# Cross attention and top-1 experts: four tiles in work per TensorE step, M held twice, splits in chunks

## What was changed

Only the second part changes.

- M has two sets of split buffers, chosen by the parity of the batch. The four chunks of the next batch's M are split at steps 1 (chunk 0), 2 (chunks 1 and 2) and 3 (chunk 3) of the batch, the low parts all by GpSimd (before: two by VectorE, two by GpSimd, all in the last step). Only for batch 0 does VectorE still make two.
- V*Wo is split in four chunks (before: two halves), each as soon as its part of the last product with the old one is done; GpSimd makes the low parts of three, VectorE of one.
- A third transpose bank; "attended" and "made" share one PSUM bank. In a step TensorE now makes both transposes first, then scores, attended, gate, hid, and made last. VectorE chooses the expert and masks "hid" at the end of the same step in which hid is made (before: at the start of the next).
- The expert weights are loaded into the raw buffer of V*Wo, after batch 0's V*Wo has been split, and split in the first step.

```diff
-        m_hi, m_lo = (sb(f"m_{n}", [P, MW], F32R) for n in ("hi", "lo"))
+        m_hi, m_lo = ([sb(f"m{p}_{n}", [P, MW], F32R) for p in range(2)] for n in ("hi", "lo"))
...
-        turn = [pb(f"turn{n}") for n in range(2)]
+        turn = [pb(f"turn{n}") for n in range(3)]
         score = pb("score", (P, 2, 512))
-        attended, hid, made, gate = pb("attended"), pb("hid"), pb("made"), pb("gate")
-        we_loaded, we_hi_ready, we_lo_ready = sem("we_loaded"), sem("we_hi_ready"), sem("we_lo_ready")
+        summed = pb("summed")
+        hid, gate = pb("hid"), pb("gate")
...
+        M_BESIDE = ((), (0,), (1, 2), (3,))
+        VW_POOL, VW_DVE = (0, 2, 3), (1,)
...
+            sp.wait_ge(vw_lo_by_pool, len(VW_POOL))
+            sp.wait_ge(vw_lo_by_dve, len(VW_DVE))
+            sp.dma_start(vw_raw[:, :].rearrange("p (k w) -> p k w", k=KT), w_experts).then_inc(we_loaded, 16)
...
+            def step(b, t, par):
+                done, far = neighbour(b, t, -1), neighbour(b, t, 2)
+                new_vw = t == 0 and is_tile(b) and not (isinstance(b, int) and b == 0)
+                if far:
+                    deviation(2, far[2])
+                if is_tile(b) and is_tile(b + 1):
+                    for c in M_BESIDE[t]:
+                        m_low(b + 1, c, 1 - par)
+                if new_vw:
+                    vw_low(b, 0)
                 if is_tile(b):
                     n = b * TT + t
                     pool.wait_ge(scale_ready, n + 1)
                     nc.gpsimd.tensor_tensor(probs[:, :, :], probs[:, :, :], row_scale[:, :].unsqueeze(2).to_broadcast([P, XH, S]),
                                             ALU.mult).then_inc(probs_ready, 1)
-                if last_scored:
-                    m_low(b + 1, 2)
                 if done:
                     deviation(3, done[2])
-                if ahead:
-                    deviation(2, ahead[2])
-                if t == 0 and is_tile(b) and not (isinstance(b, int) and b == 0):
-                    vw_low(b)
+                if new_vw:
+                    vw_low(b, 2)
+                    vw_low(b, 3)
+                if isinstance(b, int) and b == 0 and t == 0:
+                    we_low(0)
+                    we_low(2)
...
-            m_low(0, 0)
-            m_low(0, 2)
             deviation(2, 0)
+            m_low(0, 0, 0)
             deviation(2, 1)
-            vw_low(0)
-            pool.wait_ge(we_hi_ready, 1)
-            nc.gpsimd.tensor_tensor(wg[:, :, 1, :], wg_raw[:, :, :], raw(wg[:, :, 0, :]), ALU.subtract).then_inc(we_lo_ready, 1)
-            for k in range(KT):
-                pool.wait_ge(we_hi_ready, k + 2)
-                nc.gpsimd.tensor_tensor(we_lo[:, k, :], we_raw[:, k, :], raw(we_hi[:, k, :]), ALU.subtract).then_inc(we_lo_ready, 1)
+            m_low(0, 2, 0)
+            for c in VW_POOL:
+                vw_low(0, c)
...
+            def split_m(b, c, par):
+                if c == 0 and not (isinstance(b, int) and b == 0):
+                    act.wait_ge(m_loaded, b * 16)
+                    if not (isinstance(b, int) and b == 1):
+                        act.wait_ge(score_full, (b - 1) * TT)
+                nc.scalar.activation(m_hi[par][:, chunk(c)], m_raw[:, chunk(c)], ACT.Copy).then_inc(m_hi_ready, 1)
+            def split_vw(b, c):
+                if c == 0:
+                    act.wait_ge(vw_loaded, b * 16 + 16)
+                if not (isinstance(b, int) and b == 0):
+                    act.wait_ge(attended_full, (b * TT - 1) * CHUNKS + c + 1)
+                nc.scalar.activation(vw_hi[:, chunk(c)], vw_raw[:, chunk(c)], ACT.Copy).then_inc(vw_hi_ready, 1)
...
+                if is_tile(b) and is_tile(b + 1):
+                    for c in M_BESIDE[t]:
+                        split_m(b + 1, c, 1 - par)
+                if new_vw:
+                    split_vw(b, 0)
...
+                if start:
+                    act.wait_ge(we_loaded, 16)
+                    for k in range(KT):
+                        nc.scalar.activation(we_hi[:, k, :], vw_raw[:, chunk(k)], ACT.Copy).then_inc(we_hi_ready, 1)
...
+                if made_tile:
+                    low(flat(ht_lo), turn[1][:, :], flat(ht_hi), ht_hi_ready, made_tile[2] + 1, ht_ready)
                 if ahead and not start:
                     low(flat(xt2_lo), turn[0][:, :], flat(xt2_hi), xt2_hi_ready, ahead[2] + 1, xt2_ready)
-                if last_scored:
-                    m_low(b + 1, 3)
                 if far:
-                    layernorm2_moments(far)
+                    normalise(2, x1[:, far[1], :], far[2])
                 if done:
                     normalise(3, x2[:, done[1], :], done[2])
-                if far:
-                    normalise(2, x1[:, far[1], :], far[2])
+                if t == 0 and here is not None and not start:
+                    vw_low(b, VW_DVE[0])
+                if start:
+                    we_low(1)
+                    we_low(3)
+                if gated:
+                    _, gt, n = gated
+                    choose_expert(n, gt)
+                    dve.wait_ge(hid_full, n + 1)
+                    nc.vector.tensor_tensor(hidden[:, :].rearrange("p (e r) -> p e r", e=E),
+                                            hid[:, :].rearrange("p (e r) -> p e r", e=E),
+                                            gate_one[:, :].unsqueeze(2).to_broadcast([P, E, R]), ALU.mult).then_inc(hidden_ready, 1)
                 if made_tile:
                     _, mt, n = made_tile
                     dve.wait_ge(made_full, n + 1)
-                    nc.vector.scalar_tensor_tensor(x2[:, mt, :], made[:, :], gate_scale[:, mt:mt + 1], x2[:, mt, :],
+                    nc.vector.scalar_tensor_tensor(x2[:, mt, :], summed[:, :], gate_scale[:, mt:mt + 1], x2[:, mt, :],
                                                    ALU.mult, ALU.add).then_inc(out_ready, 1)
-                if t == 0 and here is not None and not start:
-                    vw_low(b)
-            m_low(0, 1)
-            m_low(0, 3)
             for n in range(2):
                 layernorm2_moments((0, n, n))
                 normalise(2, x1[:, n, :], n)
                 if n == 0:
+                    m_low(1)
                     low(flat(xt2_lo), turn[0][:, :], flat(xt2_hi), xt2_hi_ready, 1, xt2_ready)
+            m_low(3)
...
                 if done:
                     n = done[2]
+                    if here is not None:
+                        pe.wait_ge(xt2_ready, n + 2)
                     for half in range(2):
-                        if half == 0:
-                            pe.wait_ge(xt2_ready, n + 2) if here is not None else None
-                        elif made_tile is not None and neighbour(b, t, -4) is not None:
-                            pe.wait_ge(ht_ready, n - 2)
                         transpose_tile(turn[half], lambda k: probs[:, :, :].rearrange("p h s -> p (h s)")[:, (half * 4 + k) * P:(half * 4 + k + 1) * P],
                                        4, probs_ready, n + 1, pt_full)
-                if here is not None and not second:
-                    make_scores(b, t, here)
-                if isinstance(here, int) and here == 0:
-                    turn_ahead(ahead)
                 if gated:
+                    transpose_tile(turn[2], lambda k: ln[3][4][:, k * P:(k + 1) * P], KT, xn_ready[3], gated[2] + 1, xt3_full)
+                if here is not None and not (start or second):
+                    make_scores(b, t, here, par)
+                if done:
+                    db, dt_, n = done
+                    pe.wait_ge(pt_ready, n * 2 + 2)
+                    if before:
+                        pe.wait_ge(out_ready, before[2] + 1)
+                    for g in range(PAIRS):
+                        c, first = divmod(g, PAIRS // CHUNKS)
+                        if dt_ == 0 and first == 0:
+                            if c in VW_DVE:
+                                pe.wait_ge(vw_lo_by_dve, db * len(VW_DVE) + VW_DVE.index(c) + 1)
+                            else:
+                                pe.wait_ge(vw_lo_by_pool, db * len(VW_POOL) + VW_POOL.index(c) + 1)
+                        last = product(nc, summed[:, :], [p[:, g, :] for p in (pt_hi, pt_lo)],
+                                       [w[:, g * D:(g + 1) * D] for w in (vw_hi, vw_lo)], g == 0, g == PAIRS - 1)
+                        if first == PAIRS // CHUNKS - 1:
+                            last.then_inc(attended_full, 1)
+                if made_tile:
+                    transpose_tile(turn[1], lambda k: hidden[:, k * P:(k + 1) * P], KT, hidden_ready, made_tile[2] + 1, ht_full)
+                if ahead:
...
                     turn_ahead(ahead)
-                if made_tile:
-                    n = made_tile[2]
-                    pe.wait_ge(ht_ready, n + 1)
-                    if not (isinstance(n, int) and n == 0):
-                        pe.wait_ge(out_ready, n)
-                    for k in range(KT):
```

(142 more changed lines are left out.)

126 lines of the change are left out of this document (67 added, 59 removed).

## The computation

```python
x = x + attn(_layernorm(x), ...)                      # 16 heads of 32, causal
x = x + xattn(_layernorm(x), ctx, mask, Wq, Wk, Wv, Wo)
x = x + ffn(_layernorm(x), A, Bw, Wg)

# xattn: 16 query heads, 8 key/value heads of 128, 64 context rows
q = text @ Wq; k = ctx @ Wk; v = ctx @ Wv             # k, v repeated for 2 query heads each
attn = softmax(where(mask, q @ k.T / sqrt(128), -inf))
out = (attn @ v) @ Wo

# ffn: top-1 of 8 experts of rank 64
prob = softmax(x @ Wg.T); gate = argmax(prob)
h = (x @ A.T) * one_hot(gate)                          # 8 experts side by side: 512 columns
y = (h @ Bw.T) * 4.0 * prob[gate]
```

## Baseline

| | |
|---|---|
| timed runs | 1720.44, 1721.91, 3871.68 us; median 1721.91 us |
| span of the profiled execution | 1720.1 us |
| TensorE matmul busy | 1570.6 us (91%) |
| VectorE busy | 1271.6 us (74%) |
| ScalarE busy | 837.5 us (49%) |
| GpSimd busy | 369.6 us (21%) |
| from 1000 us to 1720 us: TensorE, VectorE, ScalarE, GpSimd busy | 656.51, 562.32, 198.47, 196.95 us |

### Profiler output for the unedited kernel

One profiled execution on the slowest core, in us unless ns is written; L12 is line 12 of the kernel. 1 busy time (PEld: TensorE's weight loads), 2 busy tenths in 40 slices (PEclk: granted clock), 3 DMA queues, 4 the chain that ended last, 5 costly groups with the idle time before them and its releaser, 6 DMA issues. The chain is left out here.

```text
span 1720.1 us, 30317 instructions
## 1 busy us (share of the span) xinstructions
PE 1570.6 (91%) x10720; PEld 1288.7 (75%) x10720; DVE 1271.6 (74%) x2429; ACT 837.5 (49%) x1976; POOL 369.6 (21%) x329
## 2 busy tenths in 40 slices
PE   7886989999999999999999758999999999999996
PEld 5665778778787877878787636877878787878785
DVE  4354687777878778787777857979797979797963
ACT  4443577676776767676676721323232322222220
POOL 2240111021110212111021142313132323232310
PEclk9998999999999999999999978999999999999998
DMA  9998443433434324333432341222212222122000
GB/s 317 330 295 249 89 109 75 99 93 93 116 68 126 74 66 120 89 97 74 110 79 70 111 197 62 74 74 74 73 73 73 73 73 73 73 73 79 19 19 19
DMA packets 75155, 178.52 MB, mean 104 GB/s; under 512 B 9392, under 2 KB 9520, under 8 KB 71344
## 3 DMA queue, kind: packets, MB, share of 16 engines
q1 hardware_dynamic: 75056, 177.07, 34.9%
HBM read 76.37 MB, written 50.33 MB: 74 GB/s over the span
## 5 line engine op out<-in xcount | busy, mean ns | idle before, releaser
L772 DVE TENSOR_REDUCE a_neg_max<-a_score 128x1 f32<-128x384 f32 (+3 forms) x352 | 224.2, 637 | 119.7 <-PE a_score L887 119.0
L676 ACT ACTIVATE a_probs<-a_score,a_neg_max 128x384 f32<-128x384 f32 (+3 forms) x512 | 267.1, 529 | 86.6 <-DVE a_neg_max L772 49.6
L779 DVE TENSOR_TENSOR a_pt_lo<-a_turned,a_pt_hi 128x512 f16<-128x512 f32 (+1 forms) x352 | 223.1, 634 | 12.1 <-ACT a_pt_hi L685 10.6
L896 PE MATMUL a_turned<-ident,a_probs 128*128 128x128 f32 x1280 | 210.7, 283 | 21.6 <-ACT a_probs L676 21.4
L685 ACT ACTIVATE a_pt_hi<-a_turned 128x512 f16<-128x512 f32 (+1 forms) x352 | 197.0, 560 | 64.6 <-PE a_turned L896 64.2
L622 POOL TENSOR_TENSOR a_y<-a_y_sum,a_y_rec 128x128 f32<-128x128 f32 x128 | 51.1, 399 | 661.4 <-DVE a_y_sum L793 661.4
L885 PE MATMUL a_score<-a_stack 96*128 96x384 f32 (+3 forms) x512 | 182.4, 393 | 1.3 <-DMA a_stack<-a_qk 1.3
L916 PE MATMUL a_out_y<-a_v,a_pt_hi 128*128 128x96 bf16 x1280 | 142.5, 209 | 20.8 <-DVE a_pt_lo L779 20.2
L916 PEld LDWEIGHTS a_out_y<-a_v,a_pt_hi 128*128 128x128 f16 x1280 | 98.8, 98 | 81.6 <-issue 44.1
L896 PEld LDWEIGHTS a_turned<-ident,a_probs 128*128 128x128 f32 x1280 | 134.6, 141 | 24.4 <-ACT a_probs L676 24.1
L1133 POOL TENSOR_TENSOR b_probs<-b_probs,b_row_scale 128x1024 f32<-128x1024 f32 x32 | 61.0, 1905 | 361.9 <-DVE b_row_scale L1333 361.9
(11 more groups left out here) (177 smaller groups left out, 4171.3 us busy)
## 6 DMA issues: line engine op xcount, KB each, us to landing
a_stack<-a_qk SPq DMA_DIRECT2D x384, 128.0 KB, 2.4
m_dram<-c_m_out SPq DMA_DIRECT2D x8, 2048.0 KB, 13.2
vw_dram<-shared SPq DMA_DIRECT2D x32, 512.0 KB, 8.4
shared<-m_dram SPq DMA_DIRECT2D x8, 2048.0 KB, 8.1
b_vw_raw<-vw_dram SPq DMA_DIRECT2D x8, 2048.0 KB, 8.4
c_w_raw<-w_group_dram SPq DMA_DIRECT2D x7, 1280.0 KB, 11.2
x_in<-x_dram SPq DMA_DIRECT2D x8, 1024.0 KB, 5.4
a_x_res<-x_dram SPq DMA_DIRECT2D x8, 1024.0 KB, 7.7
```

Of the source, the lines that this page charges most:

```text
L676: ins = nc.scalar.activation(probs[:, n % 2, k * width:(k + 1) * width], score[n % 2][:, k * width:(k + 1) * width], ACT.Exp, bias=neg_max ...
L772: nc.vector.tensor_reduce(neg_max[:, c:c + k], score[n % 2][:, 0:k * width].rearrange("p (h s) -> p h s", h=k), AX, ALU.max, negate=True). ...
L779: nc.vector.tensor_tensor(pt_lo[:, n % 2, 0:width], turned[n % 2][:, 0:width], pt_hi[:, n % 2, 0:width], ALU.subtract).then_inc(pt_ready, 1)
L896: last = nc.tensor.transpose(turned[n % 2][:, c * P:(c + 1) * P], probs[:, n % 2, c * P:(c + 1) * P], ident[:, :])
```

## Measured

Change in run time: -1.8%.

The changed kernel took 1689.1 us (1687.8 to 1691.7), 0.982 of the time before (1721.2 us), with an interval of 0.981 to 0.984: 32 us less, clear of the noise but under 2%. The forecast was 1690.

The account below looks back on a forecast made before the run. The prediction took TensorE to set the pace, with only gaps to win: 22 us at batch boundaries, 6 at the end and 3 at the start sum to 31 us, so about 1690 us, range 1674 to 1712.

Parts of the forecast that it names:

- TensorE sets the pace: In the part that changes, TensorE was taken as the limit, its matmuls busy 656.5 of 720 us.
- its busy time stays as it is and only gaps can be won: In the part that changes, the change takes none of TensorE's matmuls away, so only gaps between them can shrink.
- the loss at a boundary as measured (4.9 us): Between batches: two batches take 83.0 us each, four ordinary tiles 78.1 us; seven such losses are 34 us.
- Boundaries, 22 us: Between batches: about 5.5 us of VectorE freed, 1.7 us of loss kept, so a gain of 7 x 3.2 = 22 us.
- VectorE has only half a microsecond to spare per step: In each step the new order leaves VectorE about half a microsecond free, by a count of its instructions.
- 1.7 us still lost per boundary, as GpSimd's chunks slow VectorE: Between batches: GpSimd gets the chunks and VectorE slows while it works, so 1.7 us of loss stays at each.
- End, 6 us: After the last hid: the other made product fills the 4.7 us gap, earlier steps shorten a little; 6 us won.
- Start, 3 us won: At the second part's start: layer norm comes ahead of M's low parts, expert weights come later; 3 us net gain.

## Looking back

### Why the prediction was right, and where it was wrong

**The main cause of the gain is the new order of the step, on TensorE and VectorE together: it takes away TensorE's wait for the masked hid at every batch boundary.** These are the kernels compared; the last five are the changed one with parts put back. The last column, from one profiled execution each, leaves out the first part and the start, whose lengths vary by themselves:

| kernel | time, us | from the scores of tile 4 to the end, us |
|---|---|---|
| before the change | 1721.2 | 627.0 |
| changed | 1689.1 | 590.2 |
| M split as before | 1693.8 | 596.5 |
| V*Wo split as before | 1702.0 | 600.2 |
| both split as before | 1699.0 | 601.5 |
| expert chosen in the next step | 1720.2 | 621.0 |
| both splits and the choice as before | 1719.3 | 616.8 |

With both splits as before but the new order kept, 25.5 of the 36.8 us won from tile 4 on stay won. The new splits are worth the other 11.3 us, and only beside the early choice: beside the late one they gain nothing (621.0 against 616.8 us). What waits TensorE has left with the old splits and the new order are at most 1.1 us each from 1100 to 1580 us, where it had up to 2.5 us before.

**How much of it is the early choice of the expert is only known in part.** With the choice alone moved back, the kernel took 1720.2 us, and 30.8 of the 36.8 us were gone. Of these, 9.5 are at the end, 12.8 are spread over all seven batches, and 8.5 come on top in two batches in which VectorE stood still for a reason that the trace doesn't give. With the old splits the choice cost 15.3 us: 9.1 at the end, 6.2 in the same two places, and nothing in the other batches. So the early choice is shown to win some 9 us at the end and to be what lets the new splits pay. But in no kernel with the new order did TensorE wait for the masked hid between 1100 and 1580 us (16.2 us before), with the late choice neither. So there the early choice isn't what took the wait away. What is left is the order on TensorE with the third transpose bank and the shared one; these weren't put back, together or one by one.

**How it works.** In the old order VectorE chose the expert at the start of a step, ahead of the scores' softmax, and TensorE wanted the masked hid right behind the scores. Whenever VectorE came late from splitting V*Wo, TensorE waited: 16.2 us in 480 us. In the new order gate and hid come ahead of the made product on TensorE, and the masked hid is transposed only behind the attended product. VectorE chooses while TensorE is still at the made product, for which VectorE otherwise waits 2.0 us in two of three steps, and stands ready 2.8 us before the scores end. With the choice put back these two numbers turned round: 2.0 us of waiting for the made product, 0.4 us ahead of the scores.

**A wait of TensorE cost more than its length.** In six of seven boundaries before the change, its clock fell from 2.4 to 1.2 GHz behind the wait of 2.3 to 2.5 us for the masked hid, and matmuls followed each other at 0.43 instead of 0.23 us for some 3 us. The step took 23.7 to 24.0 us, and 22.3 us in the one boundary where the same wait left the clock alone. The six together lost 9.2 us by it, out of the 24.0 us won at the boundaries. The changed kernel kept the clock at 1.00 behind its waits of 1.5 us. Over the tiles 4 to 28 the clock was 0.98 before and 1.00 after.

**The total (1690 us forecast, 1689.1 measured) was right, partly by errors that cancel.**

- *TensorE sets the pace: right; its busy time stays as it is and only gaps can be won: wrong.* An ordinary tile takes 19.5 us before and 19.6 after. But over the second part, 33.5 us shorter, the busy time of the same matmuls fell from 654.8 to 638.0 us, so the gaps gave only half of the gain. The forecast had no term for the clock. Since it took the loss at a boundary as measured (4.9 us), what the lower clock cost was inside that figure unseen.
- *Boundaries, 22 us: right in size (24.0 us) by luck, wrong in cause.* The forecast explained the gain by taking M and V*Wo off VectorE and by having M a batch ahead. With M alone put back the kernel took 1693.8 us, with V*Wo alone 1702.0 us. With both put back, 11.2 of these 24.0 us were lost and 12.8 stayed, with VectorE's work at the boundary what it was before. The trace before could have said so for M: TensorE waited 2.4 us in 480 us for its low part.
- *VectorE has only half a microsecond to spare per step: wrong.* It had 2.8 us ahead of the scores in 18 of 24 steps. Half a microsecond (0.4) is what it has with the late choice. The choice now fills a wait, and doesn't add to the step.
- *1.7 us still lost per boundary, as GpSimd's chunks slow VectorE: right.* Six of the seven first steps took 21.3 to 21.4 us instead of 19.6. In them VectorE's subtraction of the row maximum took 3.34 us instead of 1.23, beside a GpSimd subtraction that began 0.13 us earlier. The low part of hidden came late by that, and TensorE waited 1.5 us. The 2.8 us to spare lie ahead of the scores and don't help behind them. With the GpSimd chunk moved behind the softmax, the meeting moved to the normalisations, and the time stayed (1689.0 us).
- *End, 6 us: too small, 12.8 measured.* The forecast counted the gap of 4.7 us before the last made product and a little more, but in each of the last three steps TensorE had waited for the masked hid, 7.2 us in all, and ran at a clock of 0.91 from tile 31's scores on, where the changed kernel has 0.99. With the late choice put back the end took 56.1 us instead of 46.7 (59.5 before), 6.1 us of these waits were back, and the clock was 0.91 again.
- *Start, 3 us won: wrong, 3.3 us lost, about 2 of them by chance.* The layer norm does come earlier, but the last low part of M that VectorE makes now stands behind the normalisation of the second tile and beside GpSimd's V*Wo chunks, and TensorE waited 9.1 us for it. This is read from the trace alone; the old order of the start wasn't tried. VectorE and then GpSimd, and TensorE's wait:

```profile
1017.74 2.56 DVE L1294 TENSOR_SCALAR b_xn<-b_x,b_moments,b_rstd 128x512 f32<-128x512 f32 x1 [0.68 <-POOL b_rstd L1137]
1020.22 3.39 DVE L1324 TENSOR_TENSOR b_m_lo<-shared,b_m_hi 128x1024 fp32r<-128x1024 f32 x1
```

```profile
1020.12 8.22 POOL L1146 TENSOR_TENSOR b_vw_lo<-b_vw_raw,b_vw_hi 128x1024 fp32r<-128x1024 f32 x3
```

```profile
PE b_score L44 <- DVE b_m_lo L1324: 9.1, 1, 9.1
```

Here GpSimd's subtraction began 0.10 us ahead of VectorE's. In the kernel with only the choice moved back, whose start is the same code, VectorE began first, by 0.12 us. Its subtraction took 1.21 instead of 3.39 us, and the first scores came 15.0 us after the start of the second part, not 17.4:

```profile
1022.75 1.21 DVE L1324 TENSOR_TENSOR b_m_lo<-shared,b_m_hi 128x1024 fp32r<-128x1024 f32 x1
```

```profile
1022.87 5.84 POOL L1146 TENSOR_TENSOR b_vw_lo<-b_vw_raw,b_vw_hi 128x1024 fp32r<-128x1024 f32 x2 [0.32 <-ACT b_vw_hi L1215]
```

**How VectorE and GpSimd meet.** In the first step of the last batch VectorE was first, by 0.05 us, and there GpSimd's subtraction took 3.46 instead of 2.39 us and VectorE's 1.23; that step took 19.6 us:

```profile
1587.70 1.23 DVE L1360 TENSOR_TENSOR b_probs<-b_probs,b_row_max 128x1024 f32<-128x1024 f32 x1
```

```profile
1587.75 3.46 POOL L1146 TENSOR_TENSOR b_vw_lo<-b_vw_raw,b_vw_hi 128x1024 fp32r<-128x1024 f32 x1 [4.78 <-ACT b_vw_hi L1215]
```

With GpSimd first by 0.13 us VectorE's took 3.34 us, near 2.39 + 1.23 less the 0.13; with VectorE first by 0.05 us GpSimd's took 3.46 us, near the same sum. So the later one waits for nearly the whole of the other's instruction. The Trainium skill says in "SBUF — State Buffer", section "Who interferes with whom", that a VectorE instruction with two SBUF inputs contends with a GpSimd instruction that reads SBUF, and "Issue order, not op shape, decides who blocks." These rows agree on both points. What a tenth of a microsecond decides here was worth about 2 us each time.

### What to carry to other kernels

When two engines follow fixed orders, look first for the instruction that the pacing engine waits for at its heaviest (here the masked hid, 16.2 us, not M, 2.4 us), and put its making where its own engine waits anyway, or its use later in the pacing engine's order. Where TensorE waits, look at its granted clock behind the wait: here each long wait cost up to 1.7 us more than its length. Spare time counts only ahead of the point where it lies: 2.8 us before the scores did nothing for a delay behind them. Moving work to GpSimd, or along its order, moves the meeting with VectorE; count the blocked instruction wherever it lands. And a part put back can disturb the kernel in a place of its own, as the late choice did in two batches: look where in the trace the time went before naming its price.

### What the runs showed of the hardware

- TensorE's granted clock fell from 1.00 to 0.50 for some 3 us behind six of seven waits of 2.3 to 2.5 us, each at a batch boundary, and stayed at 1.00 behind the seventh. It also fell behind the waits of 4.9 and 4.6 us of the kernel with the late choice. It stayed at 1.00 behind the six waits of 1.5 us in the changed kernel.
- VectorE at times stood still before an instruction with nothing to wait for in the trace: 2.3 and 4.1 us in one step, 2.4 and 3.9 us in another (late choice, new splits), 2.8 us in one step and 1.8 us in another (late choice, old splits). Each was in the first step of the second or third pass of the loop over pairs of batches. In the changed kernel none shows. What makes them stays open, but there is a trace of it: in the kernel with the late choice the queue q14, which carries instructions, moved a packet within each of the four stands, and eight from 1240 to 1450 us; in the changed kernel it moved none there. So instructions that VectorE had to load anew are a likely cause, not a shown one. Over the whole execution it moved 34 packets against 24.
- The first part, the same code in all these kernels, ended up to 10 us apart in the profiled executions (1002.9 and 1012.7 us), as much as some of the effects sought here. Only its own stretch of the trace measures the part that was changed.
